# Mamba-2 layer and feed-forward on one core: ones-products moved behind the y half and the states, PSUM banks dealt out anew, second output added behind the next scores

## The diff under test

The ones-products are issued behind the second y half and the states, just ahead of the second output. They and the second output take banks of the projections' ring (0 to 2) instead of the other ring (5 to 7). VectorE takes the mean square behind its second y half and adds the first output at the end of the quarter; the second output, which it added at the start of the next quarter, it now adds behind that quarter's scores. Its y half adds x * D to YD first and the grown YO last, the grown part being written over the loaded factors; the load of the next factors waits for the end of the half, and TensorE's next y half waits for the product with YO. GpSimd's part has no edits.

```diff
@@ xp_order / m_order: which bank holds what
+                w = step_units(t)[2]
                 for c in range(NC):
+                    if (t, c) == (LAST, 2):
+                        order += [("T", 0, kt) for kt in range(KT)]
                     order += [s for s in step_slices(t, c) if s[0] != "out"]
+                    if c >= 2 and w is not None:
+                        order += [("ssq", w, c - 2), ("out", w, O_AT[c][1])]
...
-                    elif w is not None:
-                        order += [("out", w, O_AT[c][0]), ("ssq", w, c - 2)] + states + [("out", w, O_AT[c][1])]
...
+                    if c >= 2 and w is not None:
+                        order.append(("out", w, O_AT[c][0]))
+                    if v is not None and c + 1 < NC:
+                        order += [("st", v, c, 0), ("st", v, c, 1)]
@@ load_growth
                 if c > 1:
-                    sp.wait_ge(s_ye, n_ye[u, c - 1, 1])
+                    sp.wait_ge(s_y, n_y[u, c - 1, 1])
@@ VectorE y_half
+                grown = ebc[:, 4 * h:4 * h + 4, :]
+                if c:
+                    dve.wait_ge(s_y, n_y[u, c, h] - 1)
+                for n in range(4):
+                    k = 4 * h + n
+                    x = x_ch[:, u % 3, k, tok(c)]
+                    last = dve.scalar_tensor_tensor(ytmp[:, n, :] if c else x, x, cpar[:, d, PAR_D + k:PAR_D + k + 1], YD[:, tok(n)],
+                                                    op0=ALU.mult, op1=ALU.add)
                 if c:
                     dve.wait_ge(s_e, 32 * ((NC - 1) * u + c))
-                    dve.wait_ge(s_y, n_y[u, c, h] - 1)
-                    dve.tensor_tensor(ytmp[:], YO[:].rearrange("p (k n) -> p k n", k=4), ebc[:, 4 * h:4 * h + 4, :],
-                                      ALU.mult).then_inc(s_ye, 1)
+                    dve.tensor_tensor(grown, YO[:].rearrange("p (k n) -> p k n", k=4), grown, ALU.mult).then_inc(s_ye, 1)
                     dve.wait_ge(s_ye, n_ye[u, c, h])
-                    dve.tensor_tensor(ytmp[:], flat, ytmp[:], ALU.add).then_inc(s_yf, 1)
-                    dve.wait_ge(s_yf, n_yf[u, c, h])
-                    flat = ytmp[:]
-                for n in range(4):
-                    k = 4 * h + n
-                    dst = x_ch[:, u % 3, k, tok(c)]
-                    last = dve.scalar_tensor_tensor(dst, dst, cpar[:, d, PAR_D + k:PAR_D + k + 1], flat[:, n, :], op0=ALU.mult, op1=ALU.add)
+                    last = dve.tensor_tensor(x_ch[:, u % 3, 4 * h:4 * h + 4, tok(c)], ytmp[:], grown, ALU.add)
                 last.then_inc(s_y, 1)
@@ VectorE step
-                if pending(t, c):
-                    add_out(*pending(t, c))
                 if v is not None:
...
                     with_dt(v, c)
                     scores(v, c)
+                if pending(t, c):
+                    add_out(*pending(t, c))
...
                         reduced(w, O_AT[c][1])
-                        mean_square(w, c - 2)
-                        add_out(w, O_AT[c][0])
                     if v is not None:
                         y_half(v, c, 1)
-                        if c + 1 < NC:
-                            state(v, c)
+                    if w is not None:
+                        mean_square(w, c - 2)
+                    if v is not None and c + 1 < NC:
+                        state(v, c)
+                    if w is not None:
+                        add_out(w, O_AT[c][0])
@@ TensorE y_half
                     if before[1]:
-                        pe.wait_ge(s_yf, n_yf[before])
+                        pe.wait_ge(s_ye, n_ye[before])
@@ TensorE step
                     if w is not None:
                         project_out(w, O_AT[c][0])
-                        sum_squares(w, c - 2)
                     if v is not None:
                         y_half(v, c, 1)
                         if c + 1 < NC:
                             states(v, c)
                     if w is not None:
+                        sum_squares(w, c - 2)
                         project_out(w, O_AT[c][1])
```

More of the change, by code:

```diff
@@ L177, in build @@
         n_smm = n_st = early
-        n_ye = n_yf = late
+        n_ye = late
         n_ssq = n_rs = n_rstd = table((u, s) for u in range(NU) for s in range(2))
@@ L188, in build @@
         s_tap, s_xdt, s_pm, s_cb, s_ye = sem("s_tap"), sem("s_xdt"), sem("s_pm"), sem("s_cb"), sem("s_ye")
-        s_yf, s_y, s_yg, s_st, s_std = sem("s_yf"), sem("s_y"), sem("s_yg"), sem("s_st"), sem("s_std")
+        s_y, s_yg, s_st, s_std = sem("s_y"), sem("s_yg"), sem("s_st"), sem("s_std")
         s_red, s_rs, s_acc = sem("s_red"), sem("s_rs"), sem("s_acc")
@@ L214, in xp_order @@
             for t in range(LAST + 1):
+                w = step_units(t)[2]
                 for c in range(NC):
+                    if (t, c) == (LAST, 2):
+                        order += [("T", 0, kt) for kt in range(KT)]
                     order += [s for s in step_slices(t, c) if s[0] != "out"]
-            order += [("T", 0, kt) for kt in range(KT)] + [("A", 0, 0)]
+                    if c >= 2 and w is not None:
+                        order += [("ssq", w, c - 2), ("out", w, O_AT[c][1])]
             for b in range(BATCH):
-                if b:
-                    order.append(("A", b, 0))
+                order.append(("A", b, 0))
                 for o in range(OT):
@@ L238, in m_order @@
                         order += [("xt", v, c, 0), ("xt", v, c, 1)]
-                    states = [("st", v, c, 0), ("st", v, c, 1)] if v is not None and c + 1 < NC else []
-                    if c < 2:
-                        order += states
-                    elif w is not None:
-                        order += [("out", w, O_AT[c][0]), ("ssq", w, c - 2)] + states + [("out", w, O_AT[c][1])]
-                    else:
-                        order += states
+                    if c >= 2 and w is not None:
+                        order.append(("out", w, O_AT[c][0]))
+                    if v is not None and c + 1 < NC:
+                        order += [("st", v, c, 0), ("st", v, c, 1)]
             return order
@@ L255, in m_bank, with out_bank @@
             return bank[5 + M_AT[what] % MB]
+        def out_bank(w, c):
+            return m_bank(("out", w, c)) if ("out", w, c) in M_AT else xp_bank(("out", w, c))
         def next_chunk(t, c):
@@ L333, in load_growth @@
                 if c > 1:
-                    sp.wait_ge(s_ye, n_ye[u, c - 1, 1])
+                    sp.wait_ge(s_y, n_y[u, c - 1, 1])
                 elif u:
-                    sp.wait_ge(s_ye, n_ye[u - 1, NC - 1, 1])
+                    sp.wait_ge(s_y, n_y[u - 1, NC - 1, 1])
                 rows = ecs[b, c, g * GH:(g + 1) * GH, :].rearrange("(k j) l -> j k l", j=2)
@@ L871, in y_half @@
                 dve.wait_ge(s_ymm, n_ymm[u, c, h])
-                flat = YD[:].rearrange("p (k n) -> p k n", k=4)
+                grown = ebc[:, 4 * h:4 * h + 4, :]
[6 more added lines that the diff above has]
+                                                    op0=ALU.mult, op1=ALU.add)
                 if c:
                     dve.wait_ge(s_e, 32 * ((NC - 1) * u + c))
-                    dve.wait_ge(s_y, n_y[u, c, h] - 1)
-                    dve.tensor_tensor(ytmp[:], YO[:].rearrange("p (k n) -> p k n", k=4), ebc[:, 4 * h:4 * h + 4, :],
-                                      ALU.mult).then_inc(s_ye, 1)
+                    dve.tensor_tensor(grown, YO[:].rearrange("p (k n) -> p k n", k=4), grown, ALU.mult).then_inc(s_ye, 1)
                     dve.wait_ge(s_ye, n_ye[u, c, h])
-                    dve.tensor_tensor(ytmp[:], flat, ytmp[:], ALU.add).then_inc(s_yf, 1)
-                    dve.wait_ge(s_yf, n_yf[u, c, h])
-                    flat = ytmp[:]
-                for n in range(4):
-                    k = 4 * h + n
-                    dst = x_ch[:, u % 3, k, tok(c)]
-                    last = dve.scalar_tensor_tensor(dst, dst, cpar[:, d, PAR_D + k:PAR_D + k + 1], flat[:, n, :], op0=ALU.mult, op1=ALU.add)
+                    last = dve.tensor_tensor(x_ch[:, u % 3, 4 * h:4 * h + 4, tok(c)], ytmp[:], grown, ALU.add)
                 last.then_inc(s_y, 1)
@@ L919, in mean_square @@
                 dve.wait_ge(s_ssq, n_ssq[w, s])
-                src = m_bank(("ssq", w, s))[:, 0:4].rearrange("p (c n) -> p c n", c=2)[:, :, 0]
+                src = xp_bank(("ssq", w, s))[:, 0:4].rearrange("p (c n) -> p c n", c=2)[:, :, 0]
                 dve.tensor_scalar(rst[:, 0, 2 * s:2 * s + 2], src, 1.0 / GC, EPS, ALU.mult, ALU.add).then_inc(s_rs, 1)
@@ L930, in add_out @@
                 if g == 0:
-                    dve.tensor_scalar(acc[:, b, c, :], m_bank(("out", w, c))[:], scale, None, ALU.mult).then_inc(s_acc, 1)
+                    dve.tensor_scalar(acc[:, b, c, :], out_bank(w, c)[:], scale, None, ALU.mult).then_inc(s_acc, 1)
                 else:
-                    dve.scalar_tensor_tensor(acc[:, b, c, :], m_bank(("out", w, c))[:], scale, acc[:, b, c, :],
```

(23 more changed lines are left out.)

## What the kernel has to compute

```python
# attention part: layer norm, projection, causal convolution of 4 taps, silu
proj = layernorm(x) @ in_proj_w.T                      # gate 8192, x 8192, B 8x128, C 8x128, dt 128
x, B, C = split(silu(conv(xBC) + conv_b))
# chunked scan, chunks of 128 tokens, 8 groups of 16 heads of 64 channels
Ydiag = (C @ B.T * decay_mask) @ (x * dt)
Yoff  = (C @ state_before_the_chunk) * exp(cumulated)
state = state * chunk_decay + (B * decay).T @ (x * dt)
y  = Ydiag + Yoff + x * D
yg = y * silu(gate)
rstd = rsqrt(mean(yg ** 2 over the 1024 channels of the group) + 1e-5)
attn = (yg * rstd * norm_w) @ out_proj_w.T
x = x + layernorm(attn)
# feed-forward part: gated, 1376 wide, with low-rank additions
x = x + layernorm(ffn(layernorm(x)))
```

## Baseline

| | |
|---|---|
| median of 3 runs | 2156.13 us (2144.61 to 2159.21) |
| profiled execution | 2153.94 us, span 2152.1 us |
| granted TensorE clock, mean | 0.938 |
| PE busy | 1901.9 us (88%) |
| DVE busy | 1453.8 us (68%) |
| ACT busy | 1308.6 us (61%) |
| POOL busy | 824.2 us (38%) |
| chain that ended last | PE 54%, DVE 22%, ACT 10%, issue 8%, DMA 4%, POOL 2% |

### Profiler output for the unedited kernel

How to read it: one execution, slowest core, us unless ns; L and a number is a source line. 1 busy time by engine, 2 the same in 40 slices (tenths; PEclk the granted TensorE clock), 3 DMA queues, 4 the chain that set the end, 5 groups by cost and what they waited for, 6 DMA issues and landing times.

```text
span 2152.1 us, 27982 instructions
## 1 busy us (share of the span) xinstructions
PE 1901.9 (88%) x9936; PEld 1531.5 (71%) x9936; DVE 1453.8 (68%) x2124; ACT 1308.6 (61%) x2532; POOL 824.2 (38%) x632
## 2 busy tenths in 40 slices
PE   5588798989999898989898989898989888799897
PEld 4466677767777787777776777777767766677686
DVE  4477867786768677877778676868786877523212
ACT  4677657575757575767666666666766665323232
POOL 2122425243525252434433433444242523345353
PEclk9799999999999999999999999999999999999998
DMA  3325332342334232524152324332443242113342
GB/s 101 135 86 150 98 118 73 117 121 89 110 97 141 83 116 79 159 71 129 62 153 63 130 69 147 91 110 90 126 106 99 91 134 87 54 59 108 98 118 74
DMA packets 134249, 222.95 MB, mean 104 GB/s; under 512 B 11616, under 2 KB 65632, under 8 KB 125664
## 3 DMA queue, kind: packets, MB, share of 16 engines
q1 hardware_dynamic: 134112, 221.17, 34.1%
HBM read 215.88 MB, written 5.24 MB: 103 GB/s over the span
## 4 chain that ended last, share of the span: by engine, by line
PE 54%; DVE 22%; ACT 10%; issue 8%; DMA 4%; POOL 2%; SPq 0%; ACTq 0%; POOLq 0%; DVEq 0%
PE bank L1199 13%; PE bank L1201 12%; PE bank L1200 12%; PE bank L1259 5%; DVE ssum L916 4%; PE bank L1269 4%; DVE x_ch L822 3%; DMA raw<-w_stream 3%; PE bank L1253 3%; DVE x_ch L885 3%; DVE pm L867 3%; ACT pm L639 2%; PE bank L1236 2%; ACT sw_h L567 1%; DVE ytmp L876 1%
## 5 line engine op out<-in xcount | busy, mean ns | idle before, releaser
L437 POOL TENSOR_TENSOR sw_l<-raw,sw_h 128x512 fp32r<-128x512 f32 x334 | 463.3, 1394 | 871.8 <-ACT sw_h L567 871.6
L1199 PE MATMUL bank<-xT_h,sw_h 128*128 128x512 f32 x1336 | 550.9, 412 | 11.8 <-DVE x_ch L822 7.6
L1201 PE MATMUL bank<-xT_l,sw_h 128*128 128x512 f32 x1336 | 526.4, 394 | 0.0
L1200 PE MATMUL bank<-xT_h,sw_l 128*128 128x512 f32 x1336 | 526.3, 394 | 0.0
L822 DVE SCALAR_TENSOR_TENSOR x_ch<-bank,cpar,x_ch 128x511 f32<-128x511 f32 (+2 forms) x384 | 286.8, 747 | 66.0 <-ACT x_ch L615 57.0
L639 ACT ACTIVATE pm<-pm,gs 128x128 f32<-128x128 f32 x1024 | 321.3, 396 | 0.0
L1199 PEld LDWEIGHTS bank<-xT_h,sw_h 128*128 128x128 f32 x1336 | 255.5, 191 | 77.8 <-issue 17.2
L1200 PEld LDWEIGHTS bank<-xT_h,sw_l 128*128 128x128 f32 x1336 | 255.6, 191 | 56.6 <-issue 7.1
L1201 PEld LDWEIGHTS bank<-xT_l,sw_h 128*128 128x128 f32 x1336 | 254.4, 190 | 55.8
L615 ACT ACTIVATE x_ch<-bank,cpar 128x512 f32<-128x512 f32 x128 | 99.5, 777 | 268.7 <-PE bank L1201 267.8
L1199 PE MATMUL bank<-wo_h,yT_h 128*128 128x512 f32 x600 | 249.0, 415 | 7.7 <-POOL yT_l L473 7.7
(11 more groups left out here) (116 smaller groups left out, 2650.1 us busy)
## 6 DMA issues: line engine op xcount, KB each, us to landing
raw<-w_stream SPq DMA_DIRECT2D x352, 256.0 KB, 3.2
pm<-css SPq DMA_DIRECT2D x64, 1024.0 KB, 4.8
ebc<-ecs SPq DMA_DIRECT2D x96, 256.0 KB, 6.2
raw<-f_stream SPq DMA_DIRECT2D x92, 256.0 KB, 2.8
acc<-x_in SPq DMA_DIRECT2D x8, 256.0 KB, 4.3
gsd<-acc SPq DMA_DIRECT2D x2, 1024.0 KB, 4.4
gs<-gsd SPq DMA_DIRECT2D x16, 128.0 KB, 3.0
x_ch<-x_in SPq DMA_DIRECT2D x8, 256.0 KB, 5.2
```

The costliest lines, as they stand in the source:

```text
L437: pool.tensor_tensor(sw_l[:, d, :], src, sw_h[:, d, :].bitcast(fp32), ALU.subtract).then_inc(s_lo, 1)
L1199: pe.matmul(to, lh, rh, start=first, stop=False)
L1200: pe.matmul(to, ll, rh, start=False, stop=False)
L1201: return pe.matmul(to, lh, rl, start=False, stop=last)
```

## Measured

The edit cost 2.6% of the run time.

| | before | after |
|---|---|---|
| median of 4 runs | 2153.46 us (2144.61 to 2159.21) | 2211.78 us (2198.70 to 2215.56) |
| ratio of the times | | 1.0264, 95% interval 1.0207 to 1.0321 |
| span of the profiled execution | 2152.1 us | 2213.8 us |
| granted TensorE clock, mean | 0.938 | 0.933 |
| PE busy | 1901.9 us | 1916.7 us |

A forecast was written before the change was run, and what follows sets the result against it. TensorE was taken to bound the scan part. Per unit 1.4 + 2 x 0.7 = 2.8 us, times 16 about 45 us, less some 15 us for the later addition, gave about +30 us: 2186 us, range 2135 to 2222.

The forecast's parts named there:

- The pause ahead of the ones-products goes: TensorE's 106.2 us in 31 waits for VectorE's sum vanish, as these products move behind the second y half and states.
- It comes back in front of the second output products: TensorE likely waits there for GpSimd's low parts, made after the root, with the mean square behind VectorE's second y half.
- Where the output products begin: Second output products: 1.4 us later in the last quarter (1073.0 against 1071.60), no gain in the third (about 1045.8).
- The clock, 0.7 us a quarter: The later pause lets TensorE's clock fall right before 24 long products, estimated at 0.7 us more a quarter.
- Adding the second output behind the next quarter's scores: VectorE's later addition of the second output gives back perhaps 0.5 us a quarter, some 15 us.
- The way to the other side: In most units GpSimd ends before TensorE's y half and states; 60 of 106 us kept, about 2096 us; faster by over 1%: 0.2.

## Review

### Why the prediction was right on the way and short on the size

The kernel became slower, as forecast, and by the forecast's path; the loss was 58 us where 30 were forecast. The main cause: the ones-products were made late, but GpSimd still took the reciprocal root, which hangs on them, before the low parts for which TensorE's next long products wait. The pause moved from ahead of the ones-products (106.2 us in all) to ahead of the second output products (120.7 us), and a part of it (56.1 us, before 10.5) stayed ahead of the second y half. With nothing changed but the order of these two on GpSimd, the kernel took 2070.8 us in place of 2211.8 us, and TensorE's wait for the low parts fell from 120.7 to 33.3 us. With the ones-products and the mean square put back and all the rest of the change kept, it took 2142.0 us.

Point by point:

- *The pause ahead of the ones-products goes.* Right: 106.2 us became 0.6 us.
- *It comes back in front of the second output products, over mean square, root and low part, and behind VectorE's whole second half.* Right, as the reordering on GpSimd shows. The part that VectorE's second half has in the chain was seen in the traces only (in 27 of 30 quarters VectorE takes the mean square right behind it, in the c = 3 whose timeline was read the half ends at 1108.8 us and the ones-products at 1106.9 us) and was not tried alone.
- *Where the output products begin.* It was forecast 1.4 us later in the last quarter and equal in the third. Measured on average: 0.92 us and 0.34 us later, 18 us in sum where 1.4 x 16 = 22 us were forecast. In the third quarter the pause of 5.49 us was to shrink by about 2.5 us and became 2.76 us, ahead of the second half. The saving and the price nearly cancelled there; the root took 1.61 us in place of 0.70 us in these quarters, which is more than the 0.34 us that were left over.
- *The clock, 0.7 us a quarter, about 22 us in all.* This was the term of the sum that was mis-sized. The output products and what follows them to the end of the quarter took 1.43 us (third quarter) and 1.53 us (last) longer, 43 us in sum. The forecast's 0.7 us was an estimate beside the durations of four short ones-products (0.98 us behind one pause, 0.58 us behind another), which do not measure it; products of 512 columns stand 0.43 us from one another at the low level and 0.23 us at the high one, so 8 of them at the low level already cost 1.6 us. What the forecast did not have is that the stretch ahead of them got its clock back (0.85 to 0.91 and 0.92 to 0.98): TensorE's busy time grew by 14.8 us over the whole kernel. In the last quarter that gave no time back, because there the chain over VectorE and GpSimd, not TensorE, set when the output products began; it only made TensorE's pause longer.
- *Adding the second output behind the next quarter's scores gives back 0.5 us a quarter, some 15 us.* Not seen; this term of the sum had no row behind it and came to at most 1 to 2 us. The quarters c = 0, where the addition was also moved, are equal within 0.4 us in sum, and with the ones-products put back the quarters c = 3 are shorter by 1.2 us in sum. VectorE had waited for the output's last product ahead of the addition (82.8 us in all); now it waits for other products of TensorE instead, such as the turned x (127.1 us in all, 5.2 us before). What the kernel with early ones-products is ahead of before lies in the quarters c = 2 and c = 1 (7 and 6 us in sum in the profiled executions), where no addition was moved.
- *The forecast of 2186 us* was thus +30 us where +58 us were measured: the slower products gave twice their term (43 for 22 us), the later start a little less (18 for 22 us), and the credit for the later addition (15 us) was all but none.
- *The way to the other side* (GpSimd through before TensorE, 60 us kept, about 2096 us) did not occur: in each of the 30 quarters with a y half TensorE waited 3.3 to 4.2 us for the low parts. With GpSimd's two operations exchanged the low parts no longer hang on the chain, and 79 us are kept (2070.8 us against 2150.1 us for the kernel before on the same chip).

The rewritten y half was not in the forecast's sum. With the old one in its place the changed kernel took 2205.4 us, 6 us less, with the two kernels' runs overlapping; it was seen to matter only once the chain over GpSimd was gone (2054.0 against 2070.8 us).

### What to carry to other kernels

When an operation is issued later to spare one engine a wait, follow its result through every engine's queue: what stands behind its reader, in an engine that nobody edited, becomes late with it. Order each helper engine's queue by which result the bounding engine needs first. And price a pause of TensorE with what runs after it as well: here the long products behind the pause took 43 us more, against 18 us for their later start, while TensorE's own time ahead of that pause fell by some 25 us. What counts is the sum over the quarter, not one stretch of it.

### What the runs showed of the hardware that was not expected

- GpSimd's root on 128x2 elements took 0.70 us in all quarters before. After, it took 1.60 to 1.62 us in all 15 quarters c = 2 with a y half, and 0.70 us in all quarters c = 3. Only in the former does VectorE scale the state, two tensors out of SBUF, at the same moment:

```profile
1078.91 1.23 DVE L895 TENSOR_TENSOR st<-st,gs 128x1024 f32<-128x1024 f32 x1
1079.07 1.62 POOL L485 TENSOR_TENSOR rst<-rst,half_neg 128x2 f32<-128x2 f32 x1 [10.20 <-DVE rst L924]
```

  The Trainium skill, "GPSIMD Engine Reference", section 1, names such a contention: GpSimd's SBUF interfaces are shared with VectorE when that one has two SBUF inputs. The trace agrees. So does the kernel with the low parts first: in 10 of its 15 quarters c = 2 the root runs beside this scaling and takes 1.61 to 1.68 us; in the other 5 VectorE is at an operation with one input in SBUF and one in PSUM when the root starts, and the root takes 0.69 to 0.70 us. An isolated run was not made.
- A pause did not settle the clock by its own length. In the third quarter of the unit shown TensorE paused 2.76 us ahead of the second half both in the changed kernel and in the one with the low parts first. In the former the eight products behind it took 2.08 us, in the latter 1.16 us, and the granted clock of the whole quarter was 0.79 and 1.00:

```profile
1071.40 2.08 PE L1257 MATMUL bank<-c_ch,st 128*128 128x128 f32 x8 [2.76 <-DVE ebc L886]
```

```profile
995.58 1.16 PE L1260 MATMUL bank<-c_ch,st 128*128 128x128 f32 x8 [2.76 <-DVE ebc L889]
```

  The two kernels do not differ cleanly in this. Behind this same pause (2.7 to 2.8 us, 14 third quarters in each) the eight products took 1.16 us 2 times and 1.74 to 2.08 us 12 times in the changed kernel, and 1.16 to 1.21 us 9 times and 2.08 us 5 times with the low parts first. Why the same pause let the clock fall in one quarter and not in another was not settled.
